# Attention stage on one core: another order of TensorE's work within a head pair, an earlier output projection, four wide maxima

### Which function is being tuned?

```python
def _L0_attn_b_ref(x, w_qkv, w_o):          # x after layernorm: 16 batches x 1024 tokens x 256
    heads, d = 16, 16
    qkv = x @ w_qkv.T * hid ** (-0.5)
    ...
    scores = jnp.einsum('bhqd,bhkd->bhqk', q, k) * d ** (-0.5)
    attn = jax.nn.softmax(scores, axis=-1) * (s / np.sqrt(s - 1.0))
    out = jnp.einsum('bhqk,bhkd->bhqd', attn, v) * s ** (-0.5)
    ...
    return out @ w_o.T * hid ** (-0.5)
```

### What does the change do?

TensorE's calls within a pair come in another order. The projection moves from behind the score by key 23 to behind number 12 (the 13th). The values of a pair end a pair six half chunks further on, so the next pair begins with the second half of chunk 5 and not of chunk 2, and the matmuls left for behind the last pair are fewer. Four tiles (2, 3, 5, 13) and not three (8, 11, 13) are reduced 1024 wide. A tile's number is its place in the pair plus 8, modulo 16, so that they now lie in places 10, 11, 13 and 5. ScalarE evacuates the values and the projection's output ahead of exponential 13, before 16 and 24. Tile 15 now takes the other head first.

```diff
         NT = 2 * KC
         LEAD = 8
-        OUT_AT, MAX_AT, VALUES_AT, INVERT_AT = 24, 19, 16, 10
-        FIRST_HEAD = (1, 1, 1, 1, 1, 1, 1, 1, 1, 1, 1, 1, 1, 1, 1, 0)
-        WHOLE = (8, 11, 13)
+        OUT_AT, MAX_AT, VALUES_AT, INVERT_AT = 13, 19, 13, 10
+        FIRST_HEAD = (1, 1, 1, 1, 1, 1, 1, 1, 1, 1, 1, 1, 1, 1, 1, 1)
+        WHOLE = (2, 3, 5, 13)
...
-                last_values(2, (1,)), last_values(3, (0,)), keys(0), query(0, (0,)), keys(1), query(0, (1,))
-                query(1, (0,)), keys(2), last_values(3, (1,)), last_values(4, (0,)), query(1, (1,)), keys(3, 5)
-                query(2, (0,)), keys(5), query(2, (1,)), last_values(4, (1,)), last_values(5, (0,)), query(3), keys(6)
-                query(4, (0,)), keys(7, 9), last_values(5, (1,)), last_values(6, (0,)), keys(9), query(4, (1,))
-                keys(10), query(5), keys(11), last_values(6, (1,)), keys(12), query(6), keys(13), last_values(7, (0,))
-                keys(14, 16), query(7), last_values(7, (1,)), keys(16), query(8), keys(17, 19), query(9, (0,))
-                values(pp, pb % 4, 0), next_max_rows(), keys(19), query(9, (1,)), keys(20), query(10, (0,)), keys(21)
-                query(10, (1,)), values(pp, pb % 4, 1, (0,)), keys(22), query(11, (0,)), keys(23), query(11, (1,))
-                output(), query(12, (0,)), keys(24, 26), query(12, (1,)), keys(26), query(13, (0,))
-                values(pp, pb % 4, 1, (1,)), query(13, (1,)), keys(27, 29), query(14, (0,))
-                values(pp, pb % 4, 2, (0,)), query(14, (1,)), keys(29, 31), query(15), keys(31)
+                keys(0), query(0), keys(1, 3), query(1, (0,)), last_values(5, (1,)), keys(3), query(1, (1,))
+                query(2, (0,)), keys(4), last_values(6, (0,)), keys(5), query(2, (1,)), query(3, (0,)), keys(6, 8)
+                query(3, (1,)), last_values(6, (1,)), last_values(7, (0,)), keys(8), query(4, (0,)), keys(9)
+                query(4, (1,)), query(5, (0,)), keys(10), last_values(7, (1,)), keys(11), query(5, (1,))
+                query(6, (0,)), keys(12), output(), query(6, (1,)), keys(13, 15), query(7), keys(15)
+                values(pp, pb % 4, 0), keys(16), query(8), keys(17, 19), query(9, (0,)), values(pp, pb % 4, 1)
+                next_max_rows(), query(9, (1,)), keys(19, 21), query(10), keys(21), values(pp, pb % 4, 2, (0,))
+                keys(22), query(11), keys(23), values(pp, pb % 4, 2, (1,)), keys(24), query(12), keys(25)
+                values(pp, pb % 4, 3, (0,)), keys(26), query(13), keys(27, 29), query(14, (0,))
+                values(pp, pb % 4, 3, (1,)), values(pp, pb % 4, 4, (0,)), query(14, (1,)), keys(29, 31), query(15)
+                keys(31), values(pp, pb % 4, 4, (1,)), values(pp, pb % 4, 5, (0,))
             batches(pair)
-            values(NP - 1, (NP - 1) % 4, 2, (1,))
-            for kc in range(3, KC):
+            values(NP - 1, (NP - 1) % 4, 5, (1,))
+            for kc in range(6, KC):
                 values(NP - 1, (NP - 1) % 4, kc)
```

### Where does the old version spend its time?

One profiled execution on the slowest core, in us unless ns is written; L12 is line 12 of the kernel. 1 busy time (PEld: TensorE's weight loads), 2 busy tenths in 40 slices (PEclk: granted clock), 3 DMA queues, 4 the chain that ended last, 5 costly groups with the idle time before them and its releaser, 6 DMA issues. The chain is left out here.

```text
span 5565.0 us, 134545 instructions
## 1 busy us (share of the span) xinstructions
PE 5221.0 (94%) x49324; PEld 3514.6 (63%) x49324; DVE 4482.6 (81%) x8920; ACT 3620.3 (65%) x6690; POOL 1563.4 (28%) x2072
## 2 busy tenths in 40 slices
PE   7999757999998989999999999999999996899998
PEld 6777546999997854444444444444444445699998
DVE  7888776555556679999999999999999977655554
ACT  5777553333334548988888898888888885333332
POOL 4555544333330000111111111111111115433332
PEclk9999978999999979999999999999999998999999
DMA  2222392222227962333333333333333324222221
GB/s 76 79 79 79 104 274 92 91 88 88 88 68 249 331 202 71 92 90 90 88 91 90 90 88 93 90 90 87 93 91 88 85 73 141 72 91 89 88 87 48
DMA packets 460826, 582.06 MB, mean 105 GB/s; under 512 B 89426, under 2 KB 339676, under 8 KB 454248
## 3 DMA queue, kind: packets, MB, share of 16 engines
q1 hardware_dynamic: 434696, 510.71, 30.8%
q0 software_dynamic: 24576, 64.56, 3.6%
q10 hardware_dynamic: 1120, 1.07, 0.1%
HBM read 372.15 MB, written 220.19 MB: 106 GB/s over the span
## 5 line engine op out<-in xcount | busy, mean ns | idle before, releaser
L1815 ACT ACTIVATE at_p<-at_psE 128x512 f32<-128x512 f32 x4096 | 2142.3, 601 | 261.7 <-PE at_psE L1948 207.0
L1860 DVE TENSOR_REDUCE at_best<-at_psM 128x1 f32<-128x512 f32 x3328 | 2046.7, 678 | 16.1 <-PE at_psM L1922 7.0
L1948 PE MATMUL at_psE<-at_q,at_k 50*128 50x512 f32 x4096 | 1317.4, 439 | 26.3 <-DMA at_q<-at_nm_lo 24.2
L1922 PE MATMUL at_psM<-at_k,at_q 48*128 48x512 f32 x4096 | 1320.7, 441 | 20.2 <-DMA at_k<-scratch_qk 16.6
L1958 PE MATMUL at_psO<-at_p,at_v 128*17 128x256 f32 x16384 | 1159.1, 383 | 1.9
L1948 PEld LDWEIGHTS at_psE<-at_q,at_k 50*128 50x128 f32 x4096 | 650.7, 185 | 448.9 <-ACT at_p L1815 290.8
L1122 ACT ACTIVATE e_h_hi<-e_psH 128x512 fp32r<-128x512 f32 x512 | 305.8, 597 | 913.6 <-PE e_psH L90 913.6
L1196 DVE SCALAR_TENSOR_TENSOR e_h_lo<-e_psH,e_h_hi 128x512 fp32r<-128x512 f32 x512 | 354.0, 691 | 589.0 <-ACT e_h_hi L1122 589.0
L1922 PEld LDWEIGHTS at_psM<-at_k,at_q 48*128 48x128 f32 x4096 | 640.7, 186 | 290.2 <-DVE at_best L1860 129.8
L1958 PEld LDWEIGHTS at_psO<-at_p,at_v 128*17 128x17 f32 x16384 | 345.7, 96 | 559.7 <-issue 307.4
L90 PE MATMUL e_psE<-e_w_hi,e_h_hi 128*128 128x256 f32 x2048 | 582.4, 284 | 0.0
(11 more groups left out here) (209 smaller groups left out, 8344.2 us busy)
## 6 DMA issues: line engine op xcount, KB each, us to landing
e_w_raw<-in_w SPq DMA_DIRECT2D x64, 1024.0 KB, 6.3
at_q<-scratch_qk SPq DMA_DIRECT2D x768, 64.0 KB, 2.7
at_k<-scratch_qk SPq DMA_DIRECT2D x756, 64.0 KB, 2.2
scratch_qk<-cp_qkh SPq DMA_DIRECT2D x64, 512.0 KB, 4.2
scratch_qk<-cp_qkl SPq DMA_DIRECT2D x64, 512.0 KB, 4.9
scratch_ot<-at_oT SPq DMA_DIRECT2D x128, 256.0 KB, 2.5
scratch_v<-cp_va SPq DMA_DIRECT2D x32, 544.0 KB, 5.9
at_v<-scratch_v SPq DMA_DIRECT2D x126, 136.0 KB, 2.6
```

The source lines that it names most:

```text
L1815: nc.scalar.activation(P[:, u, :], bank(pp, u), ACT.Exp, scale=HD ** -0.5).then_inc(p_ready, 1)
L1860: nc.vector.reduce_max(best[j % 2][:, h, a:a + 1, qt], psM[:, bank:bank + 1, :], AX_X).then_inc(m_taken, 1)
L1922: nc.tensor.matmul(psM[:, bank, :], Q[j][r, 128 * qt:128 * qt + 128], K[j][r, 512 * h:512 * h + 512], start=True, stop=True).then_inc(m_do ...
L1948: nc.tensor.matmul(bank(pp, u), K[j][r, 128 * kc:128 * kc + 128], Q[j][r, 512 * half:512 * half + 512], start=True, stop=True).then_inc(e_ ...
```

### What were the times without the change?

| what | value |
|---|---|
| time, median of 3 runs | 5554.82 us (5554.31 to 5555.63) |
| profiled execution: its own time, its span | 5566.75 us, 5565.0 us |
| attention stage within the span | about 2000 to 4640 us |
| PE busy in 3000 to 3400 us | 394.53 of 400 us |
| DVE busy in 3000 to 3400 us | 391.48 of 400 us |
| ACT busy in 3000 to 3400 us | 356.86 of 400 us |
| POOL busy in 3000 to 3400 us | 68.08 of 400 us |

### Faster or slower?

The edit cost 0.75% of the run time.

The changed kernel takes 5603.12 us, median of 5 runs (5598.24 to 5612.53), against 5555.63 us before, median of 5 (5554.31 to 5575.54): the ratio is 1.0075, 95% interval 1.0062 to 1.0088. It is slower by about 0.75%, where 0.6% faster was forecast.

What follows compares the result with a forecast made beforehand. The prediction took TensorE and VectorE, both nearly full, to pace each attention pair together. It took 24 us of waits plus 7 us of VectorE work off 5554.8 us, giving 5524 us, range 5506 to 5546.

Steps and rivals of the forecast that it cites:

- the late split of the maxima: GpSimd's split of maxima, queued behind the projection's input split in one pair in eight; the earlier projection removes all 24 us.
- the fourth wide maximum as a gain of 7 us: On VectorE, one 1024-wide maximum for two of 512 saves about 54 ns per pair, 7 us, if VectorE paces.
- TensorE's order was taken as neutral: On TensorE, the same number of matmuls, runs of scores and blocks of values: its own work does not shrink.
- The rival that was named: Two adjacent wide maxima hold banks, TensorE waits 0.35 us per pair, 45 us in all: 5576 us; chance of slower 0.07.

### Why was the prediction wrong?

**The main cause: a wide maximum at tile 13 makes TensorE and VectorE wait for each other once in every pair.** With that tile alone put back to two halves, the changed kernel took 5546.0 us and not 5603.1: 57 us (60 by the ratios to the kernel before, 56 between the first and the last pair's maxima in the traces), and a pair fell from 20.13 to 19.70 us. VectorE's wide maxima waited for TensorE in 126 places with the tile at once, in none with it in halves. A tile reduced at once has its scores in the banks of their heads, so the one issued first goes into the upper bank, which VectorE frees second; TensorE stood there, and its run of six scores took 1.34 us where such runs take 0.90. And a wide maximum needs both scores: the new order puts a block of values between tile 13's two, so VectorE then stood 0.41 us. The kernel before reduced tile 13 at once, too; there its two scores were issued one behind the other, and nothing waited. So it is the wide maximum in the new order that costs. Both engines were full (394.5 and 391.5 of 400 us before), so nothing made up for it.

**The second cause: ScalarE takes the values ahead of the projection's output.** Both became due at exponential 13. The score by key number 15 waited for the output's bank in 119 places, 40.5 us in all, where the kernel before had as many such waits and 29.4 us. TensorE's run of six scores behind the projection took 1.29 us, and 0.97 in the kernel before; a little later VectorE's narrow maxima ran short of scores, in 121 places. With the two statements exchanged as well as tile 13 in halves, the kernel took 5526.5 us and a pair 19.49 us, 20 us and 0.21 us less than with the halves alone. With the statements exchanged and tile 13 still wide, a pair lost 0.23 us, the narrow maxima waited in 4 places, and the run took 1.08 us, 0.21 less.

**The account.** The pairs with a projection grew by 20.13 - 19.51 = 0.62 us, x 117 = 72.5 us: 0.43 for tile 13 and 0.21 for ScalarE's order, within 0.02. The long pairs, one in eight, in which TensorE waited for the maxima's DMA, went with the change and were worth 30.3 us, and the first ten pairs took 3.2 us more. 72.5 - 30.3 + 3.2 = 45.4 us, which is what the stage grew by between the first pair's maxima and the last's (2511.2 to 2556.6 us).

**The step that held: the late split of the maxima goes with the earlier projection.** It was put at 24 us. TensorE's wait for that DMA fell from 24.2 to 2.3 us, and no pair is long any more. With the projection put back late (tile 12 wide for 13, the output first) the long pairs came back, 30.4 us in all. The term was mis-sized: some pairs behind a long one were long too, and all the excess was 30.3 us.

**The step that failed: the fourth wide maximum as a gain of 7 us.** It was priced by VectorE's own time, 54 ns less per pair. That saving is real, but the price left out where the tile's two scores are issued and which bank the first one needs. In the new order, going from three wide maxima (tiles 2, 3 and 5) to four with tile 13 is not -7 but about +57 us, eight times as large and of the other sign.

**The step that was missing: TensorE's order was taken as neutral because its matmuls and blocks are the same.** With three wide maxima and the output first it is: a pair lasts 19.49 us, against 19.51 before. But the new order split the two scores of a tile that stayed wide, and it made ScalarE's two outputs due at the same place. Neither was looked at; the second alone cost 20 us.

**The rival that was named was half right.** It said that wide maxima hold banks so that TensorE waits 0.35 us in every pair, 5576 us; the size was near. It blamed the two wide tiles next to each other. With these kept and the fourth moved from tile 13 to 12 the ratio fell from 1.0075 to 1.0012, and with these kept and tile 13 in halves to 0.9967, so they were not the cause. A chance of 0.07 was too small for a mechanism that needed only one more look at the order of the calls.

The Trainium skill, "Perfetto Trace Analysis", section "Optimizing Scalar/DVE Operations", says that larger operations can help where the engine is saturated, and that breaking instructions up may help where VectorE isn't saturated but makes other engines wait. This case's traces show the gain of the second under the condition of the first: VectorE was 97 to 98% busy, in halves the tile cost it 54 ns more, and the pair became 0.43 us shorter. The same page, section "Optimization Strategy", says that a gap that repeats on an engine that should be full can mean that there is too little room for the next tile. The gap of 0.41 us on VectorE repeats in this way, in 126 places; but no run here changed the number of banks, and with the same four it went when tile 13 was taken in halves.

What stays open: the two parts of tile 13's cost, the bank that its first score needs and the values between its two scores, were not changed one by one, so what each is worth is not shown. Nor were the wide maxima of tiles 2, 3 and 5, the later end of the values and the other head first in tile 15 taken away one by one. In the fastest kernel about 0.2 us per pair is still lost where VectorE starts on the next pair's maxima: four narrow maxima take 2.65 to 2.71 us there, and four in a row take 2.48 in the changed kernel.

### What carries over to other kernels?

Where two engines are both full and pass tiles through a few banks, a larger operation is priced by when its last input arrives and by when its banks come free again, not by its own busy time. Look in the program's order for what stands between the issues of its inputs, above all blocks that feed the other engine nothing, and for who takes which bank first. When a block of work moves, follow the order of every engine at its new place, not only that of the engine whose calls moved.

### What did the runs show of the hardware?

One maximum 1024 wide out of PSUM holds VectorE 1.14 us, two of 512 hold it 2 x 0.597 us: joining them saves 54 ns. A wait of a few tenths of a microsecond in each pair cost far more than that saving, although TensorE looked 99% busy in both kernels (394.53 us of 400 before, 396.58 after): its busy share did not show which kernel was faster. VectorE's fell from 391.48 us before to 387.27 in the changed kernel, in the same window of 3000 to 3400 us, and was 396.98 us in the fastest kernel (three wide maxima, output first).
